# A gated-linear-attention block whose start is cut down to the first token group

**Profiler page.** One profiled execution on the slowest core, in us unless ns is written; L12 is line 12 of the kernel. 1 busy time (PEld: TensorE's weight loads), 2 busy tenths in 40 slices (PEclk: granted clock), 3 DMA queues, 4 the chain that ended last, 5 costly groups with the idle time before them and its releaser, 6 DMA issues.

```text
span 698.4 us, 14965 instructions
## 1 busy us (share of the span) xinstructions
PE 646.4 (93%) x4747; PEld 549.3 (79%) x4747; DVE 476.9 (68%) x1391; ACT 358.4 (51%) x883; POOL 262.6 (38%) x401
## 2 busy tenths in 40 slices
PE   5789999999999999999999999998999998899990
PEld 4767777777777777788788888887888887599980
DVE  5545555656565656578877877789998886267764
ACT  3766565665656565654323233226676762265550
POOL 4223324242424242423200000035757776356560
PEclk9999999999999999999999999999999999999995
DMA  9145535352534252322000000000322401222225
GB/s 318 36 181 129 149 73 135 71 133 63 134 75 130 73 132 70 94 51 91 19 20 23 23 23 23 23 5 1 99 89 84 140 17 36 57 67 70 73 55 188
DMA packets 46254, 57.09 MB, mean 82 GB/s; under 512 B 3688, under 2 KB 39944, under 8 KB 44024
## 3 DMA queue, kind: packets, MB, share of 16 engines
q1 hardware_dynamic: 43928, 51.73, 26.7%
q0 software_dynamic: 2272, 4.69, 2.0%
HBM read 37.79 MB, written 15.47 MB: 76 GB/s over the span
## 4 chain that ended last, share of the span: by engine, by line
PE 66%; DVE 15%; ACT 8%; issue 5%; DMA 2%; POOL 1%; ACTq 0%; DVEq 0%; SPq 0%; POOLq 0%
PE bank L1849 65%; ACT DB L1026 3%; DVE QM L1612 1%; ACT Q L997 1%; DVE QE L1613 1%; DVE XH L1588 1%; POOL expert_rows L851 1%; ACT SQ L1039 1%; DVE PB L1363 1%; DMA OT<-wmod 1%; PE bank L2014 1%; DVE XH L1266 1%; PE bank L2324 1%; DVE TMP L1388 1%; DVE ACC L1520 1%
## 5 line engine op out<-in xcount | busy, mean ns | idle before, releaser
L1363 DVE TENSOR_TENSOR PB<-bank,DB 128x512 f32<-128x512 f32 x96 | 61.8, 685 | 75.4 <-PE bank L1849 71.8
L1849 PE MATMUL bank<-HTB,WAH 128*128 128x256 f32 x512 | 103.3, 297 | 5.3 <-ACT Q L997 3.9
L1849 PEld LDWEIGHTS bank<-HTB,WAH 128*128 128x128 f32 x512 | 79.4, 190 | 22.3 <-issue 7.6
L1096 ACT ACTIVATE SIL<-bank 128x512 f32<-128x512 f32 x68 | 40.7, 598 | 104.7 <-PE bank L1849 104.7
L1026 ACT ACTIVATE DB<-NR,NC 128x256 f32<-128x256 f32 (+1 forms) x256 | 93.4, 446 | 0.2 <-DVE PB L1363 0.2
L1849 PE MATMUL bank<-HT,FWH 128*128 128x512 f32 x272 | 90.9, 415 | 0.0
L1520 DVE SCALAR_TENSOR_TENSOR ACC<-bank,COMB,ACC 128x128 f32<-128x128 f32 x256 | 72.0, 343 | 11.2 <-PE bank L1849 7.3
L1849 PEld LDWEIGHTS bank<-FW,HB 128*128 128x128 f32 x544 | 70.8, 191 | 8.5 <-DVE HB L1532 2.6
L1849 PE MATMUL bank<-FW,HB 128*128 128x128 f32 x544 | 72.0, 275 | 1.9 <-DVE HB L1532 1.9
L1849 PE MATMUL bank<-HTB,WAL 128*128 128x256 f32 x256 | 72.3, 283 | 0.0
L718 POOL TENSOR_TENSOR FWL<-FW,FWH 128x256 fp32r<-128x256 f32 x17 | 12.4, 734 | 138.0 <-ACT FWH L991 138.0
(11 more groups left out here) (257 smaller groups left out, 1394.1 us busy)
## 6 DMA issues: line engine op xcount, KB each, us to landing
NR<-decay_scratch SPq DMA_DIRECT2D x16, 1024.0 KB, 6.1
expert_rows<-FILL SPq DMA_DIRECT2D x16, 585.0 KB, 8.9
WALL<-w_ffn SPq DMA_DIRECT2D x8, 514.0 KB, 4.4
HTB<-HT SPq DMA_DIRECT2D x12, 256.0 KB, 2.5
XB<-expert_rows SPq DMA_DIRECT2D x39, 65.0 KB, 1.9
FW<-w_ffn SPq DMA_DIRECT2D x17, 128.0 KB, 2.1
YK<-result_rows SPq DMA_DIRECT2D x4, 512.0 KB, 5.2
FW<-w_ffn SPq DMA_DIRECT2D x17, 64.0 KB, 1.9
```

What stands on the lines that cost most here:

```text
L1096: nc.scalar.activation(SIL[:, k, :], bank[k][:, :], ACT.Silu).then_inc(emptied[k], 1)
L1363: nc.vector.tensor_tensor(PB[:, par, e, :], bank[first + e][:, :], DB[:, par, e, :], ALU.mult).then_inc(emptied[first + e], 1)
L1849: return nc.tensor.matmul(out_, lhsT, rhs, start=start, stop=stop, **kw)
```

**Starting point.**

- median of 3 runs: 700.33 us (700.12 to 701.05)
- profiled execution, its own time: 700.11 us
- its span: 698.4 us
- TensorE busy: 646.4 us (93%)
- VectorE busy: 476.9 us (68%)
- ScalarE busy: 358.4 us (51%)
- GpSimd busy: 262.6 us (38%)
- TensorE busy in 12 to 50 us / in 50 to 110 us: 29.9 of 38 us / 59.4 of 60 us
- VectorE busy in 50 to 110 us: 31.3 of 60 us
- `decay_scratch` written, issue to landing: 1.7 us
- `NR` read back, issue to landing: 6.1 us (median)

**Task.**

```python
h = _layernorm(x) * (1 + ca) + sa                  # ca, sa, ga: from silu(L0_c) @ L0_wmod
q, k, v = h @ Wq.T, h @ Wk.T, h @ Wv.T             # 16 heads of 64
log_decay = -softplus(h @ Wd.T + bd)               # one number per token and head
gate = sigmoid(h @ Wg.T)
out = gla_scan(q, k * gate, v, log_decay)          # s_t = exp(g_t) s_{t-1} + k_t^T v_t ; o_t = q_t s_t
out = rmsnorm(out) * norm_w * sigmoid(h @ Wog.T)
x = x + ga * (out @ Wo.T)
# then a dense mixture of 16 experts, a second attention, and a routed mixture of 8 experts
```

**Patch.** Only the first group (batches 0 and 1) is normalised, turned, modulated and given its decays ahead of the attention. The weights come in column halves of 512 into other buffers, the first halves ahead of the other groups' tokens; ScalarE converts the first halves before it modulates the group. The projections of half 0 read `HT` and need the first column halves alone; the running sums of the first two batches (32 columns) stand between its first and second step. The gates, the scaling of `WOR`, the other three groups, and the softplus and sums of the six later batches move into halves 0, 1 and 2.

```diff
-            for g in range(1, NG):
-                sp.dma_start(X[:, GT * g:GT * g + GT, :], ...).then_inc(s_x[g], 16)
-            for c in range(5):
-                sp.dma_start(WRAW[c], wa[:, c, :]).then_inc(s_wa_raw[c], 16)
+            for c in WA_ORDER:                       # (0, 3, 1, 2, 4): q, g, k, v, o
+                sp.dma_start(WRAW[0][c], wa[:, c, 0:HALF_W]).then_inc(s_wa_raw[c], 16)
+            for c in WA_ORDER:
+                sp.dma_start(WRAW[1][c], wa[:, c, HALF_W:HID0]).then_inc(s_wa_raw[5 + c], 16)
+            for g in range(1, NG):
+                sp.dma_start(X[:, GT * g:GT * g + GT, :], ...).then_inc(s_x[g], 16)
...
 # ScalarE
-            act_boundary({1: (0,), 2: (1,), 3: (2, 3)})
+            for n in range(5):
+                wa_high(n, 0)
+            act.wait_ge(emptied[5], U_mod.done("modT"))
+            modulate_group(0)
+            softplus_log(slice(0, NEAR), 1)
...
 # VectorE, before the halves
+            statistics(0)
+            normed(0)
+            wa_low(0, 0)
+            wa_low(1, 0)
+            take_modulation()
+            wa_low(2, 0)
+            dve.wait_ge(s_ht_hi, 1)
+            nc.vector.tensor_tensor(HT[:, 1, 0:S], ...).then_inc(s_ht_lo, 1)
...
+            take_decay(0)
+            softplus_arguments(slice(0, NEAR))
+            softplus_sums(slice(0, NEAR), 1)
+            take_sums(U_n, N_NEAR, slice(0, NEAR))
 # VectorE, in a half
                 for p in range(3):
                     weigh(n, hh, p)
+                    if p == 0 and at_least < 2:
+                        statistics_normed(at_least + 1)
+                    if p == 0 and at_least == 1:
+                        take_decay(1)
+                    if p == 1 and at_least == 1:
+                        statistics_normed(3)
+                    if p == 2 and at_least == 0:
+                        group_low(1)
+                        take_gates()
+                        dve.wait_ge(s_wo, 16)
+                        nc.vector.tensor_tensor(WOR[:, :, :], WOR[:, :, :], misc_of("norm_w")...)
+                    if p == 2 and at_least == 1:
+                        group_low(2)
+                        take_decay(2)
+                    if p == 0 and at_least == 2:
+                        group_low(3)
+                        take_decay(3)
+                        softplus_arguments(slice(NEAR, B))
+                    if p == 1 and at_least == 2:
+                        softplus_sums(slice(NEAR, B), 2)
...
 # TensorE
+            turn_group(0)
+            decay_group(0)
-            pe.wait_ge(s_wa_hi, 5)
-            pe.wait_ge(s_wa_lo, 2)
-            pe.wait_ge(s_wa_lo_v, 3)
-            pe.wait_ge(s_htb[0], 16)
-            for names in PROJ:
-                projections(-1, U_p1[-1], 0, 0, 0, names)
+            pe.wait_ge(s_ht_lo, 1)
+            projections(-1, U_p1[-1], 0, 0, 0, PROJ[0])
+            decay_sums(U_n, slice(0, NEAR), 1)
+            projections(-1, U_p1[-1], 0, 0, 0, PROJ[1])
+            projections(-1, U_p1[-1], 0, 0, 0, PROJ[2])
+            k = open_bank(U_gates, "gates")
...
 # TensorE, in a half, after the projections of a step and before its outputs
+                    if p == 1 and at_least < 2:
+                        turn_group(at_least + 1)
+                    if p == 2 and at_least < 2:
+                        decay_group(at_least + 1)
+                    if p == 2 and at_least == 1:
+                        turn_group(3)
+                    if p == 0 and at_least == 2:
+                        decay_group(3)
+                    if p == 2 and at_least == 2:
+                        decay_sums(U_late, slice(NEAR, B), 2)
```

More of the change, by code:

```diff
@@ L205, in build @@
         s_gb = sem("s_gb")
-        s_wa_raw = [sem(f"s_wa_raw{k}") for k in range(5)]
+        s_wa_raw = [sem(f"s_wa_raw{k}") for k in range(10)]
         s_wa_hi = sem("s_wa_hi")
@@ L271, in build @@
         link_pool = Chain(s_pchain)
-        U_mod = banks.phase([("modT", 5), ("gates", 5)])
-        U_0 = banks.phase([((name, g), k + g % 2) for g in range(NG) for name, k in (("tr", 0), ("rt", 2))])
+        U_mod = banks.phase([("modT", 5)])
+        U_0 = [banks.phase([("tr", 0), ("rt", 1)])]
         U_n = banks.phase([("n", 4)])
@@ L299, in half_table @@
             return t
+        U_p1 = {-1: banks.phase([((-1, name), k) for name, k in (
+            ("q0", 6), ("g0", 7), ("k0", 0), ("q1", 3), ("g1", 6), ("k1", 7), ("v0", 0), ("o0", 2), ("v1", 6), ("o1", 7))])}
+        U_gates = banks.phase([("gates", 1)])
+        U_0 += [banks.phase([("tr", 0), ("rt", 1)]) for g in range(1, NG)]
+        U_late = banks.phase([("n", 1)])
         base1 = list(banks.base)
-        U_p1 = {-1: banks.phase([other(-1, n) for step in PROJ for n in step])}
         U_p1[0] = banks.phase(half_table(0, False, True))
@@ L472, in weight_of @@
             return XD[:, c, k, :, D:D + 1].bitcast(F32).rearrange("p t o -> p (t o)")
[L474 to L475 removed]
+        HALF_W = HID0 // 2
+        raw_homes = [T[:, k, :, :].rearrange("p m t -> p (m t)")[:, HALF_W * h:HALF_W * h + HALF_W]
+                     for T, k in ((TO, 0), (TO, 1), (Q, 1), (KG, 1)) for h in range(2)]
+        WRAW = (raw_homes[0:4] + [SQ[:, 0, :]], raw_homes[4:8] + [V[:, 1, 0, :]])
+        WA_ORDER = (0, 3, 1, 2, 4)
         WM = OT[:, :, :, :].rearrange("p a t n -> p (a t n)")[:, 0:12 * D].rearrange("p (l n) -> p l n", l=2)
[L479 removed]
+        NEAR = GT // TT
+        NEAR_ROWS, FAR_ROWS = NEAR * H0, (B - NEAR) * H0
+        N_NEAR = PB[0:NEAR_ROWS, 0, 0, 0:S]
+        N_FAR = TMP[0:FAR_ROWS, :, :].rearrange("p t d -> p (t d)")
         def run_halves(eng, half):
@@ L593, in half @@
                     sp.wait_ge(s_decay, 3 * n + 3)
+                    if at_least == 2:
+                        sp.wait_ge(emptied[1], U_late.done("n"))
+                        sp.dma_start(rows_of_n[NEAR_ROWS:, :], N_FAR).then_inc(s_nout, 16)
+                        sp.wait_ge(s_nout, 32)
                     load_nr(b + 1, hh)
+                if at_least == 0:
+                    sp.wait_ge(s_gates, 1)
+                    sp.dma_start(gate_scratch.rearrange("l a b d -> b (l a) d"), GS[:, :, :]).then_inc(s_gates_out, 16)
+                    sp.wait_ge(s_gates_out, 16)
+                    sp.dma_start(GB[:, :, :, :].rearrange("p a b d -> p (a b d)"),
+                                 gate_scratch[0].rearrange("a b d -> (a b d)").partition_broadcast(P)).then_inc(s_gb, 16)
                 rows = ROWS // HALVES
@@ L701, in _, with deviations @@
             nc.gpsimd.memset(ONE[:, :], 1.0)
-            for g in range(NG):
+            def deviations(g):
                 pool.wait_ge(s_var, g + 1)
@@ L707, in _, with wa_low @@
                 nc.gpsimd.tensor_tensor(r, r, MHALF[:, 0:GT], ALU.pow).then_inc(s_rstd, 1)
-            for k in range(2):
-                pool.wait_ge(s_wa_hi, k + 1)
-                nc.gpsimd.tensor_tensor(WAL[:, k, :], WRAW[k], WAH[:, k, :].bitcast(F32), ALU.subtract).then_inc(s_wa_lo, 1)
+            def wa_low(n, h):
+                c = WA_ORDER[n]
+                w = slice(HALF_W * h, HALF_W * h + HALF_W)
+                pool.wait_ge(s_wa_hi, 5 * h + n + 1)
+                nc.gpsimd.tensor_tensor(WAL[:, c, w], WRAW[h][c], WAH[:, c, w].bitcast(F32), ALU.subtract).then_inc(s_wa_lo, 1)
+            deviations(0)
+            wa_low(3, 0)
+            wa_low(4, 0)
             def low(x, u):
@@ L764, in half @@
                         sum_squares(n - 1, 1 - hh)
+                    if p == 0 and at_least < 2:
+                        deviations(at_least + 1)
+                    if p == 1 and at_least == 1:
+                        deviations(3)
+                    if p == 2 and at_least == 0:
+                        low(0, 0)
+                        low(1, 1)
                     if p == 1 and hh == 0 and at_least >= 2:
@@ L774, in _ @@
             nc.gpsimd.iota(unused, [[P, ROWS // P // HALVES]], base=2 * TOKENS, channel_multiplier=1).then_inc(s_fill_row, 1)
-            low(0, 0)
-            low(1, 1)
+            wa_low(3, 1)
+            wa_low(4, 1)
             run_halves(pool, half)
@@ L959, in _, with modulate_group @@
         def _(act):
[L960 to L971, removed]
+            def modulate_group(g):
+                k = U_0[g].bank("tr")
+                act.wait_ge(filled[k], U_0[g].done("tr"))
+                for h in range(2):
+                    b = 2 * g + h
+                    for out_ in (H32[:, g % 2, S * h:S * h + S], HT[:, 0, S * b:S * b + S]):
+                        a = nc.scalar.activation(out_, bank[k][:, S * h:S * h + S], ACT.Identity,
+                                                 scale=MODT[:, 0, 1, b:b + 1], bias=MODT[:, 0, 0, b:b + 1])
+                    if b == 0:
+                        a.then_inc(s_ht_hi, 1)
+                a.then_inc(emptied[k], 1)
@@ new lines, in softplus_log, with wa_high @@
+            def softplus_log(batches, n):
```

(182 more changed lines are left out.)

70 lines of the change are left out of this document (14 added, 56 removed).

**Forecast.** TensorE was taken to bound the attention from 50 us on, behind a chain at the start. 13.5 us gained less 6 of moved work and 3.5 of stalls gave 4 us: 696.5 us, 8 in 10 between 692 and 700.5.

**Outcome.** The edit cost 1.7% of the run time.

The changed kernel takes 712.79 us (median of 4 runs, 711.37 to 714.26), against 700.65 us for the kernel before on the same chip: ratio 1.0174, 95% interval 1.0144 to 1.0204. It is slower by 12 us. The profiled execution took 714.17 us, with a span of 712.4 us.

What follows compares the result with a forecast made beforehand.

Steps and rivals of the forecast that it cites:

- The head gains 13.5 us: Start of the kernel: projections begin near 15 us and first outputs near 35 instead of 48.36, 13.5 us gained.
- TensorE's moved work costs 6 us: Dense stretch: three groups of turns and decay products at about 1.5 us each, late sums 1.5, together 6 us.
- New stalls cost 3 to 4 us: Halves 0 and 1: about 17 us of VectorE against 15 to 16 of TensorE per half, 3 to 4 us of stalls.
- the bad case: Halves 0 to 2: VectorE's queue and moved ScalarE work stall each step 1.5 us; about 702 us, slower given 0.15.
- The head's gain was carried to the end in full: Whole kernel: the sum counted all 13.5 us of the earlier start, less only 6 and 3.5 us.
- The later `NR` loads should stop nothing: After the first NR transfer: later loads have a half to spare and should cause no stop; no cost counted.
- The strongest way to the other side: Halves 0 to 2: VectorE's queue and ScalarE work stall each step 1.5 us, chain gains 11; about 702, slower 0.15.

**Why the prediction was wrong.**

It forecast 696.5 us, 4 us faster, with a range of 692 to 700.5; the kernel took 712.79 us, 12 us slower. The main cause: the work of VectorE, GpSimd and ScalarE that was moved out of the head stands in their in-order queues inside halves 0 to 2 (a half is three steps of the attention for one batch and 8 heads), ahead of the copies and scalings that TensorE waits for, and TensorE's clock falls behind some of these waits. With statistics, gates and the `WOR` scaling put back ahead of the halves and nothing taken away, the kernel took 702.77 instead of 712.79 us. With the three later groups left out on every engine (its output is another) it took 690.37, and with TensorE's part of them alone put back 694.77.

- **The head gains 13.5 us.** Right within 1 us: the first outputs, for which the forecast was made, came at 35.66 instead of 48.36 us, 12.7 us earlier, and VectorE's first weighing of scores, one of which stands in each step, 14.1 us earlier (32.53 instead of 46.66 us). The sums left at 23.14 us where 22.5 was forecast.
- **TensorE's moved work costs 6 us.** Right within 2 us: the rows of the changed kernel's trace add up to 6.3 us, and putting it alone behind the head cost 4.4.
- **New stalls cost 3 to 4 us.** This step failed, and it alone turns the sign. Between the first weighing and the fourteenth the kernel lost 26.8 us against the kernel before. TensorE's work is 6.3 us of it. TensorE's waits from 30 to 130 us grew from 3.9 to 14.5 us, 10.6 us, and half of 20.5 us at the low clock is an estimate of another 10; together that makes 27. The prediction set a total of VectorE's work in a half, 17 us, against 15 to 16 of TensorE's and took the difference. Its own figures come to less: 31.3 of 60 us is 8.1 us in a half, with 3.6 for a group and 3.9 for gates and `WOR` 15.6 in half 0, and 15.3 in half 1 with its two groups. Measured, VectorE's work and its waits for GpSimd were 15.0 and 17.2 us in halves 0 and 1, beside 14.8 and 16.9 us that TensorE needs there at the full clock (13.2 and 14.7 us before, and its moved work). By these totals there is next to no stall. The order counts: in half 1, 1.24 us of statistics, 1.48 us of waiting for a power on GpSimd and 1.57 us of normalising stood ahead of the scaling of the outputs (`OT`), and TensorE waited 2.49 us for it; the next group's, with 2.06 us of normalising, stood ahead of a `KG` copy, and TensorE waited 1.69 us. With the statistics and the powers of all groups put ahead of the halves, and nothing else changed, the kernel took 706.6 us and the waits fell to 9.2 us. The normalising had been taken at 1.1 us.
- **The clock was left out** of the halves. Before, TensorE had 2.4 GHz throughout 30 to 130 us; after, the mean was 0.90 of it, 20.5 us at 1.2 GHz, the low stretches each coming after waits of 1.1 to 2.8 us. In half 0 TensorE waited only 1.10 us for the gates, and 6.8 us at the low clock followed. With the gates and the `WOR` scaling alone put ahead of the halves the waits stayed (14.1 us) and the low time fell to 6.8 us; the kernel took 705.62 us, and its fourteenth weighing came 7.3 us earlier. The Trainium skill, "TensorE: Matmul & The Clock Gate", section "HAM oscillation — how this bites in real kernels", tells of such a kernel, whose engine waits (there for transfers), drops to half rate and is charged half of the throttled time. The trace agrees: 13.7 us less of it gave 7.3 us, and matmuls of 256 columns went from 0.40 us a pair to 0.63 us in these stretches.
- **ScalarE's moved work was named only in the bad case.** The late softplus brings two table loads of 1.28 us into half 2, and TensorE waits 1.42 us for `TG` behind them (2.64 us in the kernel of 702.77 us). The Trainium skill, "ScalarE: Activation LUTs", section "What ACT_TABLE_LOAD costs", states 1283 ns for one load; the trace has 1.28 us.
- **The head's gain was carried to the end in full.** It is not: with the later groups left out, 13.0 us at the first weighing had become 10.1 by the fourth, and 10.0 in the time. ScalarE waits 2.67 us for `NR` to land with a `Q` copy behind it, TensorE waits 2.67 us for that copy, and 3.4 us at the low clock follow.
- **The later `NR` loads should stop nothing.** Right: up to 200 us, ScalarE waited for `NR` only once, 2.34 us for the first.
- **The strongest way to the other side** was named rightly, VectorE's and ScalarE's queues stalling each step, but priced at 702 us, and its own terms do not give that: nine steps of halves 0 to 2 at 1.5 us are 13.5, with 6 us of TensorE's work against a gain of 11 that makes about 709. So the way that came true in kind was priced 7 us too low by a wrong sum. It had no clock in it.

Not settled: how far each piece of moved work in half 2 (modulation, low part, decays, softplus) makes the 6.9 us by which that half is longer than with TensorE's part alone, as no run moved one of them by itself. The traces give the waits there, 1.4 us for `Q`, 1.4 us for `OT` and 2.6 us for `TG` in the kernel of 702.77 us. The split between wait and clock rests on one profiled execution of each kernel.

**What to carry to other kernels.**

Before moving work from an idle head into a pipelined stage, look up what stands behind it in the queue of its own engine: a busy share of about half hides that a 4 us block with a round trip to another engine in it delays a hand-off of 0.7 us. Split such work, and leave in the head whatever another engine can do in time that is idle there anyway. And price a wait of the bounding engine twice, once for itself and once for the clock after it.

**What the runs showed of the hardware.**

In 30 to 130 us the granted clock fell four times after the change and never before it; each fall came behind waits of TensorE of 1.1 to 2.8 us. But not every wait did it: in the changed kernel TensorE also waited 2.49 us until 60.19 us and 1.69 us until 69.14 us, and the stage from 60 to 70 us has a clock of 1.00:

```profile
60.00:70.00 10.00, 8.12 (x66) 6.05 (x67) 7.26 (x20) 4.77 (x12) 3.46 (x7) 1.00 0.68 166
```

So which wait is followed by a fall could not be told from its length. With 4.7 us of TensorE's work added to the changed kernel the waits grew to 16.4 us and the low time fell to 13.6 us: more waiting did not mean more of the low clock.
